# A cross attention that walks each batch twice: row maxima first, then scores in turned form

## The chip, the cores and the metric

One Trainium2 chip, one of its cores. The metric is the device time of one execution in microseconds; the median of three runs of the kernel before is 2220.88 (2214.99 to 2222.03).

## The reference

x is [8, 128, 512], the context [8, 2048, 512], all in float32. The layer is x + cross attention, then x + retention with a gated MLP, then x + a mixture of experts with one expert per row. Only the first concerns the change:

```
q, k, v = layernorm(x) @ wq, ctx @ wk, ctx @ wv      # 16 heads of 32
scores  = q @ k^T + bias(head, s - t)                # [8, 16, 128, 2048]
weights = softmax(scores, axis=-1)                   # over the 2048 context rows
x       = x + (weights @ v) @ wo
```

The bias depends on the distance s - t and is the same for all far distances to the right; the kernel takes that last value off, so only the first 256 context columns carry a bias.

## The kernel before

`query_phase` makes q for all batches, keeps it in SBUF (`q_all`), splits wk and wv into a high and a low part and stores the bias table, 3 MB, to DRAM. It ends when that store has landed. `attention_phase` follows, then `retention_phase`, the MLP, routing and experts, which the change leaves alone.

Attention works on chunks of 512 context rows: `C` = 4 chunks a batch, 32 in all. Heads go in `G` = 4 groups of `HG` = 4; a group fills the 128 rows of TensorE with four times 32. A step is a chunk and a group: two of the chunk's eight projection jobs (`kv_job`; K in jobs 0 to 3, V in 4 to 7; each is twelve 128x512 products, high by high, high by low, low by high) and four heads of everything else.

Per step PE issues, in the order written out in its `run`: `scores` of the group (four heads into four PSUM banks, each head on its own 32 rows), a projection job of the next chunk, `mix` of the group before (probabilities by V, sixteen products), `turn` of two heads (four transposes of 128x128 each), another job, `turn` of two heads. DVE adds the bias (first chunk only, L488), takes each head's maximum over the chunk with its sign turned (L491), and copies half of the projections (L421) and of the turned probabilities (L428) out of PSUM. ACT takes the exponent with the row sum (L387), copies the other half (L359, L366) and makes the high part of the context (L348). POOL makes the low part (L317).

Each chunk has its own maximum, so each of the four outputs of a batch is kept (`outT`) and merged at the batch's end (`tail`): factors from the four maxima and sums, turned by PE (L586), spread over rows by `sel` (L592), multiplied and summed by DVE (L466, L469), then the output projection (L590) and the residual (L460). PE does this between the steps of the next batch's first chunk. The middle of the program is a loop of seven passes on every engine (three chunks of one batch and the first of the next); its turn is a branch.

Order is kept by semaphores. Every engine works through its own instructions in order; SP issues the loads: a 1 MB chunk of the context into one buffer each time POOL is through with it.

Of the kernel before, what the change touches and what calls it, by code (L numbers as in the profile page):

```python
# [35 lines left out]
LAG_HEADS = 8  # L36
SPLIT_PAIRS = (2, 3, 4, 5)
TAIL_AFTER_SCORES = {2: "turn", 4: "w1", 6: "w3"}
TAIL_AFTER_KV = {2: "w0", 4: "w2", 6: "proj"}
TAIL = ("turn", "w0", "w1", "w2", "w3", "proj")  # L40


class Chunk:


    def __init__(self, b, c, first, last):
        self.b, self.c, self.n = b, c, b * C + c
        self.first = first
        self.par = c % 2
        self.tail = c == 0 and not first  # L50
        self.kv_next = not (last and c == C - 1)
        self.split_next = not (last and c >= C - 2)
        self.raw_next = not last
        self.q_next = c == C - 1 and not last


def chunks(part, b):

    if part == "begin":
        return [Chunk(0, 0, True, False)]  # L60
    own = [Chunk(b, c, False, part == "end") for c in range(1, C)]
    return own if part == "end" else own + [Chunk(b + 1, 0, False, False)]


def tail_job(b, what):

    return b * len(TAIL) + TAIL.index(what)


def query_phase(nc, env):  # L70
# [3 lines left out]
    ident, wkv_hi, wkv_lo, q_all = env["ident"], env["wkv_hi"], env["wkv_lo"], env["q_all"]  # L74
    with ExitStack() as ctx:
# [17 lines left out]
        btab = sb("btab", [H, BL])  # L93
        last = sb("last", [H, 1])
# [5 lines left out]
        eps_set = sem("eps_set")  # L100
        moments = sem("moments")
        std_done = sem("std_done")
        rstd_done = sem("rstd_done")
# [8 lines left out]
        bias_last = sem("bias_last")  # L112
        bias_done = sem("bias_done")
        bias_out = sem("bias_out")

        with nc.Block() as block:
            @block.sync
            def _(sp):
# [11 lines left out]
                sp.wait_ge(bias_done, 1)  # L130
                sp.dma_start(env["bias_dram"][:], btab[:].unsqueeze(1).broadcast_to([H, T, BL])).then_inc(bias_out, 16)
                sp.wait_ge(bias_out, 16)

            @block.scalar
            def _(act):
                act.wait_ge(eps_set, 1)
                act.wait_ge(moments, 2 * B)
                act.activation(std[:], mv[:, :, 1], ACT.Sqrt, bias=eps[:]).then_inc(std_done, 1)

                act.wait_ge(wkv_in, 32)  # L140
                for i in range(2 * DC):
                    act.activation(wkv_hi[:, i, :], wkv_raw[:, i, :], ACT.Copy).then_inc(whi_done, 1)
                for k in range(1, 2 * G, 2):
                    act.wait_ge(q_done, k + 1)
                    act.activation(q_all[:, 4 * (k % 2):4 * (k % 2) + 4, k // 2, :],
                                   bank[4 + k % 2][:].rearrange("p (b t) -> p b t", b=4), ACT.Copy).then_inc(q_odd, 1)

            @block.vector
            def _(dve):
                dve.memset(eps[:], LN_EPS).then_inc(eps_set, 1)  # L150
# [3 lines left out]
                for b in range(B):  # L154
                    dve.wait_ge(moments, B + b)
                    dve.bn_aggr(mv[:, b, :], stats[:, b, :]).then_inc(moments, 1)
                dve.wait_ge(std_done, 1)
                dve.reciprocal(rstd[:], std[:]).then_inc(rstd_done, 1)
                dve.wait_ge(rstd_done, 1)
# [5 lines left out]
                dve.tensor_copy(last[:], bank[6][0:H, BL - 1:BL]).then_inc(bias_last, 1)  # L165
                dve.wait_ge(bias_last, 1)
                dve.tensor_scalar(btab[:], bank[6][0:H, 0:BL], last[:], None, ALU.subtract).then_inc(bias_done, 1)
# [36 lines left out]
def attention_phase(nc, env):  # L204

    bank = env["bank"]
    s_bank, t_bank, kv_bank, o_bank = bank[0:4], bank[4:6], bank[6], bank[7]
    ident, wkv_hi, wkv_lo, q_all = env["ident"], env["wkv_hi"], env["wkv_lo"], env["q_all"]  # L210
    with ExitStack() as ctx:
# [6 lines left out]
        raw = sb("ctx_raw", [P, DC, CS])  # L218
        ctx_hi = sb("ctx_hi", [P, 2, DC, CS], F32R)
        ctx_lo = sb("ctx_lo", [P, 2, DC, CS], F32R)  # L220
        k = sb("k", [P, 2, G, CS])
        v = sb("v", [P, 2, ST, D])
        q = sb("q", [P, G, T])
        bias = sb("bias", [P, H, BW])
        prob = sb("prob", [P, LAG_HEADS, CS])
        pT = sb("probT", [P, 2, HG, ST, T])
        oT = sb("outT", [P, C, G, T])
        wo = sb("wo_sb", [P, G, D])
        sel = sb("sel", [P, G, P])
        aT = sb("aT", [P, G, T])  # L230
        prod = sb("prod", [P, C, T])
        fT = sb("fT", [P, C * T])
        fac = sb("fac", [P, C, P])
        negm = sb("negm", [P, C, H])
        rsum = sb("rsum", [P, C, H])
        mneg = sb("mneg", [P, H])
        diff = sb("diff", [P, C, H])
        wexp = sb("wexp", [P, C, H])
        wl = sb("wl", [P, C, H])
        tot = sb("tot", [P, H])  # L240
        rtot = sb("rtot", [P, H])
        x_row = sb("x_row", [P, D])

        ctx_in = sem("ctx_in")
        ctx_hi_done = sem("ctx_hi_done")
        ctx_lo_done = sem("ctx_lo_done")
        kv_mm = sem("kv_mm")
        kv_dve = sem("kv_dve")
        kv_act = sem("kv_act")
        q_in = sem("q_in")  # L250
        s_mm = sem("s_mm")
        biased = sem("biased")
        max_done = sem("max_done")
        exp_done = sem("exp_done")
        t_even = sem("t_even")
        t_odd = sem("t_odd")
        pt_act = sem("pt_act")
        pt_dve = sem("pt_dve")
        o_mm = sem("o_mm")
        o_free = sem("o_free")  # L260
        step = sem("f_step")
        diff_done = sem("diff_done")
        wexp_done = sem("wexp_done")
        fac_done = sem("fac_done")
        tail_mm = sem("tail_mm")
        tail_free = sem("tail_free")
        merged = sem("merged")
        x_ready = sem("x_ready")
        x_stored = sem("x_stored")
        consts_in = sem("att_consts_in")  # L270
        fac_zero = sem("fac_zero")

        def is_zero(x):
            return isinstance(x, int) and x == 0

        with nc.Block() as block:
            @block.sync
            def _(sp):
                sp.sem_inc(x_stored, 16)
                sp.dma_start(raw[:], env["ctxT"][0, :, :, 0:CS]).then_inc(ctx_in, 16)  # L280
                sp.dma_start(bias[:], bass.AP(env["bias_dram"].tensor, T - 1, [[BL - 1, T], [T * BL, H], [1, BW]])
                             ).then_inc(consts_in, 16)
                sp.dma_start(sel[:], env["sel_in"][:]).then_inc(consts_in, 16)
                sp.dma_start(wo[:], env["wo"].rearrange("(c p) n -> p c n", p=P)).then_inc(consts_in, 16)
                for m in range(2):
                    sp.wait_ge(ctx_lo_done, (m + 1) * DC)
                    sp.dma_start(raw[:], env["ctxT"][0, :, :, (m + 1) * CS:(m + 2) * CS]).then_inc(ctx_in, 16)

                def run(part, b):
                    for s in chunks(part, b):  # L290
                        if s.c == 1:

                            sp.wait_ge(x_stored, (s.b + 1) * 16)
                            sp.dma_start(x_row[:], env["x"][s.b]).then_inc(x_ready, 16)
                        if s.raw_next:

                            sp.wait_ge(ctx_lo_done, (s.n + 3) * DC)
# [1441 lines left out]
```

## Time and profile before

| | us |
|---|---|
| median of three runs | 2220.88 |
| the profiled execution | 2213.21 |
| its span, first to last instruction | 2211.4 |
| query phase, to the first load of attention | 54.28 |
| attention, to the first load of retention | 1479.35 - 54.28 = 1425.07 |
| the rest | 732.05 |

| engine | busy us | share of the span |
|---|---|---|
| PE | 1981.5 | 90% |
| PEld | 1507.5 | 68% |
| DVE | 1119.0 | 51% |
| ACT | 929.5 | 42% |
| POOL | 192.9 | 9% |

PE is TensorE's products, PEld its weight loads, which run beside them. Ends of products are modelled, so the step from one start to the next tells more than a duration. A float32 product is issued as two instructions, one in the rounded format and a transpose as one.

### The profile page before, as it was taken

How to read it: one execution, taken by the hardware profiler on the slowest of the kernel's cores; microseconds unless marked ns; L12 is line 12 of the kernel's file. 1: busy time of each engine (PE TensorE's matmuls, PEld its weight loads, DVE VectorE, ACT ScalarE, POOL GpSimd, SP SyncE). 2: the span in 40 equal slices, each digit the busy share in tenths (PEclk: the TensorE clock that was granted, in tenths of full speed). 3: DMA queues.
4: the chain of work that ended last, by engine and by line, in shares of the span. 5: the costliest groups of instructions: out<-in, count | busy, mean ns of one | idle time of the engine just before them, and what ended most of it. 6: DMA issues, size and time to landing. Idle time of an engine off the chain costs nothing. (4 is left out here: it accounts for less than half of the span.)

```text
span 2211.4 us, 38807 instructions
## 1 busy us (share of the span) xinstructions
PE 1981.5 (90%) x14254; PEld 1507.5 (68%) x14254; DVE 1119.0 (51%) x1988; ACT 929.5 (42%) x2159; POOL 192.9 (9%) x188
## 2 busy tenths in 40 slices
PE   6799989989989989999999999947977998499996
PEld 3577767767757757766766766726756786499995
DVE  4255554554554454464564455456575432345553
ACT  1255445535535534544544444423124331066662
POOL 0111111101101100110111011000000000100001
PEclk9999999999999999999999999988999999599998
DMA  7301001000100100001000100021004000899993
GB/s 154 119 25 40 20 30 39 20 30 20 39 30 20 39 24 26 20 29 41 20 20 30 39 20 30 1 79 64 1 1 143 15 1 3 316 349 365 358 353 122
DMA packets 75469, 171.22 MB, mean 77 GB/s; under 512 B 6337, under 2 KB 14833, under 8 KB 70177
## 3 DMA queue, kind: packets, MB, share of 16 engines
q1 hardware_dynamic: 73824, 164.42, 21.6%
q0 software_dynamic: 1472, 4.40, 0.6%
q8 instruction: 120, 1.97, 0.4%
q14 instruction: 53, 0.43, 0.1%
HBM read 152.30 MB, written 16.52 MB: 76 GB/s over the span
## 5 line engine op out<-in xcount | busy, mean ns | idle before, releaser
L387 ACT ACTIVATE prob<-bank,negm 128x512 f32<-128x512 f32 x512 | 346.6, 687 | 224.7 <-DVE negm L491 224.7
L428 DVE COPY probT<-bank 128x512 f32<-128x512 f32 x256 | 177.0, 691 | 487.3 <-PE bank L556 487.2
L491 DVE TENSOR_REDUCE negm<-bank 128x1 f32<-128x512 f32 x512 | 326.8, 685 | 50.8 <-PE bank L548 46.4
L556 PE MATMUL bank<-ident,prob 128*128 128x128 f32 x2048 | 276.3, 278 | 7.3 <-ACT probT L366 5.0
L556 PEld LDWEIGHTS bank<-ident,prob 128*128 128x128 f32 x2048 | 231.4, 141 | 51.6 <-issue 24.9
L317 POOL TENSOR_TENSOR ctx_lo<-ctx_raw,ctx_hi 128x512 fp32r<-128x512 f32 x128 | 164.3, 1286 | 1097.8 <-ACT ctx_hi L348 1097.8
L366 ACT ACTIVATE probT<-bank 128x512 f32<-128x512 f32 x256 | 152.2, 595 | 208.0 <-PE bank L556 208.0
L532 PE MATMUL bank<-ctx_hi,wkv_hi 128*128 128x512 f32 x512 | 154.8, 425 | 14.7 <-ACT ctx_hi L348 12.2
L532 PE MATMUL bank<-wkv_hi,ctx_hi 128*128 128x512 f32 x512 | 155.6, 425 | 3.0 <-DVE v L421 1.6
L548 PE MATMUL bank<-k,q 32*128 32x512 f32 x1024 | 146.6, 642 | 10.9 <-issue 10.9
L1611 PEld LDWEIGHTS bank<-xslotT,w_sb 128*128 128x128 f32 x1280 | 146.0, 194 | 1.9 <-DVE xslotT L1558 1.2
L1611 PE MATMUL bank<-xslotT,w_sb 128*128 128x128 f32 x1280 | 146.2, 277 | 0.8 <-DVE xslotT L1558 0.8
L572 PEld LDWEIGHTS bank<-probT,v 128*32 128x32 f32 x4096 | 105.3, 110 | 56.4 <-issue 52.9
L572 PE MATMUL bank<-probT,v 128*32 128x128 f32 x4096 | 140.2, 278 | 1.0 <-DVE probT L428 1.0
L532 PE MATMUL bank<-ctx_hi,wkv_lo 128*128 128x512 f32 x512 | 140.3, 396 | 0.0
L532 PE MATMUL bank<-ctx_lo,wkv_hi 128*128 128x512 f32 x512 | 139.0, 393 | 1.3 <-POOL ctx_lo L317 1.3
L1534 ACT ACTIVATE w_hi<-w_sb 128x512 fp32r<-128x512 f32 x160 | 87.1, 615 | 124.8 <-PE bank L1624 79.3
L532 PE MATMUL bank<-wkv_lo,ctx_hi 128*128 128x512 f32 x512 | 138.6, 392 | 0.0
L532 PEld LDWEIGHTS bank<-ctx_hi,wkv_hi 128*128 128x128 f32 x512 | 88.5, 193 | 73.0 <-issue 44.2
L532 PE MATMUL bank<-wkv_hi,ctx_lo 128*128 128x512 f32 x512 | 138.0, 391 | 0.0
L532 PEld LDWEIGHTS bank<-wkv_hi,ctx_hi 128*128 128x128 f32 x512 | 87.5, 188 | 59.3 <-issue 43.1
L1566 DVE TENSOR_TENSOR w_lo<-w_sb,w_hi 128x512 fp32r<-128x512 f32 x160 | 99.9, 686 | 40.9 <-ACT w_hi L1534 40.9
(238 smaller groups left out, 2639.0 us busy)
## 6 DMA issues: line engine op xcount, KB each, us to landing
w_sb<-w SPq DMA_DIRECT2D x10, 4096.0 KB, 14.1
w_sb<-w SPq DMA_DIRECT2D x40, 1024.0 KB, 6.4
ctx_raw<-ctxT SPq DMA_DIRECT2D x32, 1024.0 KB, 5.0
slots<-zero_sb SPq DMA_DIRECT2D x17, 256.0 KB, 3.0
bias_scratch<-btab SPq DMA_DIRECT2D x1, 3072.0 KB, 34.2
down_w<-down SPq DMA_DIRECT2D x11, 256.0 KB, 2.6
xslot<-slots SPq DMA_DIRECT2D x11, 256.0 KB, 9.1
b_sb<-b SPq DMA_DIRECT2D x10, 256.0 KB, 6.5
```

The costliest lines, as they stand in the source:

```text
L317: pool.tensor_tensor(ctx_lo[:, par, i, :], raw[:, i, :], ctx_hi[:, par, i, :].bitcast(F32), ALU.subtract).then_inc(ctx_lo_done, 1)
L366: act.activation(pT[:, g % 2, j, :, :], t_bank[0][:].rearrange("p (i t) -> p i t", i=ST), ACT.Copy).then_inc(pt_act, 1)
L387: act.activation(prob[:, h % LAG_HEADS, :], s_bank[j][:], ACT.Exp, bias=negm[:, s.c, h:h + 1], accum_out=rsum[:, s.c, h:h + 1]).then_inc(e ...
L428: dve.tensor_copy(pT[:, g % 2, j, :, :], t_bank[1][:].rearrange("p (i t) -> p i t", i=ST)).then_inc(pt_dve, 1)
L491: dve.tensor_reduce(negm[:, s.c, h:h + 1], sc[:], AX.X, ALU.max, negate=True).then_inc(max_done, 1)
L532: mm = pe.matmul(kv_bank[:], lhs, rhs, start=(c == 0 and n == 0), stop=(c == DC - 1 and n == 2))
L548: pe.matmul(s_bank[j][:], q[rows, g, :], k[rows, s.par, g, :], start=True, stop=True).then_inc(s_mm, 1)
L556: mm = pe.transpose(t_bank[h % 2][:, i * P:(i + 1) * P], prob[:, h % LAG_HEADS, i * P:(i + 1) * P], ident[:])
L572: mm = pe.matmul(o_bank[j * DH:(j + 1) * DH, g * T:(g + 1) * T], v[:, par, i, h * DH:(h + 1) * DH], pT[:, g % 2, j, i, :], start=(g == 0 a ...
L1534: cp = act.activation(w2_hi[:, j, :], w2[:, j, :], ACT.Copy)
L1566: sub = dve.tensor_tensor(w2_lo[:, j, :], w2[:, j, :], w2_hi[:, j, :].bitcast(F32), ALU.subtract)
L1611: mm = pe.matmul(bank[1 + j // 4][:, j % 4 * P:(j % 4 + 1) * P], w1[:, s, c, j * P:(j + 1) * P], xT[:, c, :], start=(c == 0), stop=(c == D ...
```

## The change

Nothing is merged any more. All work is written out as one run of `STEPS` = 145 steps on every engine, without a loop. In step t:

- PE projects K and V of step t (`project`; V goes to the output's bank during the first sixteen steps), and takes the scores of step t-1 as before. DVE takes bias and maximum of them as before. No exponent is taken of them: after a batch's last chunk the minimum over its four chunks (signs turned) is the row's shift.
- Sixteen steps later (`LAG`) the same chunk and group is walked again: `scores_turned` makes the scores with context rows on partitions, sixteen products of 32 rows by 128 columns. DVE adds the shift (L466's form: one operand in PSUM, one in SBUF) and writes `probT` at once; ACT takes the exponent in place, two heads at a time. So K is kept for four chunks and V for five.
- The shift has to lie along the free axis: PE turns the maxima (`spread`, sixteen transposes a batch), ACT copies them. For the first 256 columns POOL adds the shift to a turned bias (`first_shift`), loaded for each group and batch from DRAM, where it is put during the first steps.
- Denominators: POOL adds up the probabilities over context blocks (`add_up`; four sums a step, three in a first chunk), and PE sums over partitions with ones (`sum_up`). For the last batch PE does all of it by products with ones in `mix`.
- The mixes of all four chunks of a batch collect in one bank; `divide` multiplies by the inverted sums, `output` projects.
- Scores of both walks share a ring of five banks in PSUM. ACT alone copies projections; the context comes in slices of 256 KB into two buffers. q goes to DRAM at the end of the query phase and is loaded per batch.

```diff
+RING_BANKS = 5
+LAG = C * G
+LAST_T = B * C * G
+LAST_U = LAST_T - C * G
+STEPS = LAST_T + LAG + 1
+SHIFT_STEP = LAG - 2
...
+def ring_plan():
+    place, user, last, count = {}, {}, {}, 0
+    for t in range(STEPS):
+        for kind, first, n in (("st", HG * (t - LAG), t - LAG), ("s", HG * (t - 1), t - 1)):
+            if 0 <= n < LAST_T:
+                for j in range(HG):
+                    at = count % RING_BANKS
+                    place[kind, first + j] = at
+                    user[kind, first + j] = last.get(at, ("none", 0))
+                    last[at] = (kind, first + j)
+                    count += 1
+    return place, user
...
+sp.wait_ge(bias_step, 2)
+sp.dma_start(env["bias_dram"][:], btab[:].unsqueeze(1).broadcast_to([H, T, BL])).then_inc(stored, 16)
+sp.wait_ge(q_even, G)
+sp.wait_ge(q_odd, G)
+sp.dma_start(env["q_dram"].rearrange("b p g t -> p b g t"), q_all[:]).then_inc(stored, 16)
+sp.wait_ge(stored, 32)
...
+load_ctx(0)
+load_ctx(1)
+load_q(0)
+sp.dma_start(full, bass.AP(env["bias_dram"].tensor, T - 1, [[BL - 1, T], [T * BL, H], [1, BW]])
+             ).then_inc(full_in, 16)
+for m in range(2, DC + 2):
+    load_ctx(m)
+load_bias(0)
+load_bias(1)
+load_q(1)
+load_q(2)
+sp.dma_start(wo[:], env["wo"].rearrange("(c p) n -> p c n", p=P)).then_inc(wo_in, 16)
+for t in range(STEPS):
+    n, g = divmod(t, G)
...
+def low_part(n, i):
+    pool.wait_ge(ctx_hi_done, n * DC + i + 1)
+    pool.tensor_tensor(ctx_lo[:, n % 2, i, :], raw[:, i % 2],
+                       ctx_hi[:, n % 2, i, :].bitcast(F32), ALU.subtract).then_inc(ctx_lo_done, 1)
+def first_shift(i):
+    pool.wait_ge(shift0_in[i % 2], 16 * (i // 2 + 1))
+    pool.wait_ge(shift_out, i + 1)
+    for s in range(2):
+        pool.tensor_tensor(shift0[:, i % 2, :, s, :], shift0[:, i % 2, :, s, :], shift[:, i % G],
+                           ALU.add).then_inc(shift0_done, 1)
+def add_up(u):
+    m, g = divmod(u, G)
+    b, c = divmod(m, C)
+    pool.wait_ge(exp_done, 2 * (u + 1))
+    parts = [pT[:, u % 2, :, i, :] for i in range(ST)]
+    if c == 0:
+        if b:
+            pool.wait_ge(total_mm, (b - 1) * G + g + 1)
+        pool.tensor_tensor(total[:, g], parts[0], parts[1], ALU.add).then_inc(add_step, 1)
+        parts = parts[2:]
+    for i, part in enumerate(parts):
+        pool.wait_ge(add_step, adds_done(u) - len(parts) + i)
+        pool.tensor_tensor(total[:, g], total[:, g], part, ALU.add).then_inc(add_step, 1)
...
+def keep_k(t):
+    n, g = divmod(t, G)
+    act.wait_ge(kv_mm, 2 * t + 1)
+    if n >= C:
+        act.wait_ge(st_mm, HG * (t - LAG + 1))
+    act.activation(k[:, n % C, g, :], kv_bank[:], ACT.Copy).then_inc(kv_out, 1)
+def keep_v(t):
+    n, g = divmod(t, G)
+    act.wait_ge(kv_mm, 2 * t + 2)
+    if n > C:
+        act.wait_ge(o_mm, G * (n - C))
+    act.activation(v[:, n % (C + 1), g, :], (o_bank if t < LAG else kv_bank)[:], ACT.Copy
+                   ).then_inc(kv_out, 1)
+def exponent(u):
+    for j in range(0, HG, 2):
+        act.wait_ge(shifted, HG * u + j + 2)
+        act.activation(pT[:, u % 2, j:j + 2], pT[:, u % 2, j:j + 2], ACT.Exp).then_inc(exp_done, 1)
...
+for t in range(STEPS):
+    n, g = divmod(t, G)
+    if 1 <= t <= LAST_T:
+        keep_v(t - 1)
+    if n < B * C - 1:
+        high_part(n + 1, g)
+    if 0 <= t - LAG < LAST_T:
+        exponent(t - LAG)
+    if t < LAST_T:
+        keep_k(t)
+    i = t - SHIFT_STEP
+    if i >= 0 and i % (C * G) < G and i // (C * G) < B:
+        keep_shift(i // (C * G) * G + i % (C * G))
+    if t in TURN_AT:
+        keep_turned(TURN_AT.index(t))
...
+def shift_scores(u):
+    m, g = divmod(u, G)
+    b, c = divmod(m, C)
+    if u < 2:
+        dve.wait_ge(turned, 2 * G)
+    else:
+        dve.wait_ge(o_mm, u - 1)
+        if u - 2 < LAST_U:
+            dve.wait_ge(add_step, adds_done(u - 2))
+    if c == 0:
+        dve.wait_ge(shift_out, b * G + g + 1)
+        dve.wait_ge(shift0_done, 2 * (b * G + g + 1))
+    for j in range(HG):
+        sc = ring[ring_st(u, j)][:].rearrange("p (i t) -> p i t", i=ST)
+        dve.wait_ge(st_mm, HG * u + j + 1)
+        i0 = 0
+        if c == 0:
+            i0 = 2
+            dve.tensor_tensor(pT[:, u % 2, j, 0:2], sc[:, 0:2], shift0[:, g % 2, j], ALU.add)
+        dve.tensor_tensor(pT[:, u % 2, j, i0:], sc[:, i0:],
+                          shift[:, g, j].unsqueeze(1).broadcast_to([P, ST - i0, T]), ALU.add
+                          ).then_inc(shifted, 1)
...
+def invert(i):
+    dve.wait_ge(total_mm, i + 1)
+    if i % G == 0 and i >= G:
+        dve.wait_ge(wo_mm, i // G)
+    dve.reciprocal(aT[:, i % G, :], misc[:, i % G * T:(i % G + 1) * T]).then_inc(rinv_done, 1)
+def divide(b):
+    dve.wait_ge(o_mm, (b + 1) * C * G)
+    dve.wait_ge(rinv_done, (b + 1) * G)
+    dve.tensor_tensor(aT[:], o_bank[:].rearrange("p (g t) -> p g t", g=G), aT[:], ALU.mult
+                      ).then_inc(o_done, 1)
...
+dve.wait_ge(o_mm, B * C * G)
+dve.wait_ge(wo_mm, B - 1)
+dve.reciprocal(aT[:], kv_bank[:].rearrange("p (g t) -> p g t", g=G)).then_inc(rinv_done, G)
+divide(B - 1)
+residual(B - 1)
...
+def ring_wait(user):
+    if user[0] == "s":
+        pe.wait_ge(max_done, user[1] + 1)
+    elif user[0] == "st":
+        pe.wait_ge(shifted, user[1] + 1)
+def scores(a):
+    m, g = divmod(a, G)
+    b = m // C
+    if a % (C * G) == 0:
+        pe.wait_ge(q_in[b % 3], 16 * (b // 3 + 1))
+    pe.wait_ge(kv_out, 2 * a + 1)
+    for j in range(HG):
+        ring_wait(RING_USER["s", HG * a + j])
+        rows = slice(j * DH, (j + 1) * DH)
+        pe.matmul(ring[ring_s(a, j)][:], q[rows, b % 3, g, :], k[rows, m % C, g, :],
+                  start=True, stop=True).then_inc(s_mm, 1)
+def scores_turned(u):
+    m, g = divmod(u, G)
+    b = m // C
+    for j in range(HG):
+        ring_wait(RING_USER["st", HG * u + j])
+    for i in range(ST):
+        for j in range(HG):
+            rows = slice(j * DH, (j + 1) * DH)
+            mm = pe.matmul(ring[ring_st(u, j)][:, i * T:(i + 1) * T],
+                           k[rows, m % C, g, i * P:(i + 1) * P], q[rows, b % 3, g, :],
+                           start=True, stop=True)
+            if i == ST - 1:
+                mm.then_inc(st_mm, 1)
...
+    if u >= LAST_U:
+        if u == LAST_U:
+            pe.wait_ge(kv_out, 2 * LAST_T)
+        for i in range(ST):
+            for j in range(HG):
+                mm = pe.matmul(kv_bank[j * DH:(j + 1) * DH, g * T:(g + 1) * T], ones[:],
+                               pT[:, u % 2, j, i, :], start=(c == 0 and g == 0 and i == 0),
+                               stop=(c == C - 1 and g == G - 1 and i == ST - 1))
...
+def spread(i):
+    b, g = divmod(i, G)
+    pe.wait_ge(row_max, i + 1)
+    if b == 0 and g == 0:
+        pe.wait_ge(turned_out, 2 * G)
+    elif b == 0:
+        pe.wait_ge(shift_out, i)
+    else:
+        pe.wait_ge(rinv_done, (b - 1) * G + g + 1)
+    for j in range(HG):
+        h = HG * g + j
+        mm = pe.transpose(misc[:, j * T:(j + 1) * T], mneg[:, h:h + 1].broadcast_to([P, P]), ident[:])
+    mm.then_inc(shift_mm, 1)
+def sum_up(i):
+    b, g = divmod(i, G)
+    pe.wait_ge(add_step, adds_done(C * G * (b + 1) - G + g))
+    if g:
+        pe.wait_ge(shift_out, (b + 1) * G + g)
+    elif b:
+        pe.wait_ge(x_done, b)
+    else:
+        pe.wait_ge(shift_out, G)
+    for j in range(HG):
+        mm = pe.matmul(misc[j * DH:(j + 1) * DH, g * T:(g + 1) * T], ones[:], total[:, g, j, :],
+                       start=True, stop=True)
+    mm.then_inc(total_mm, 1)
+def output(b):
+    pe.wait_ge(o_done, b + 1)
+    pe.wait_ge(shift_out, min(b + 2, B) * G)
+    if b == 0:
+        pe.wait_ge(wo_in, 16)
+    for g in range(G):
+        mm = pe.matmul(misc[:], aT[:, g, :], wo[:, g, :], start=(g == 0), stop=(g == G - 1))
+    mm.then_inc(wo_mm, 1)
...
+for t in range(STEPS):
+    if 0 <= t - LAG < LAST_T:
+        scores_turned(t - LAG)
+    if t < LAST_T:
+        project(t, 0)
+    i = t - SHIFT_STEP
+    if i >= 0 and i % (C * G) < G and i // (C * G) < B:
+        spread(i // (C * G) * G + i % (C * G))
+    if t in TURN_AT:
+        turn_bias(TURN_AT.index(t))
+    if 1 <= t <= LAST_T:
+        scores(t - 1)
+    if 0 <= t - LAG - 1 < LAST_T:
+        mix(t - LAG - 1)
+    i = t - TOTAL_STEP
+    if i >= 0 and i % (C * G) < G and i // (C * G) < B - 1:
+        sum_up(i // (C * G) * G + i % (C * G))
+    if t < LAST_T:
+        project(t, 1)
+    i = t - WO_STEP
+    if i >= 0 and i % (C * G) == 0 and i // (C * G) < B - 1:
+        output(i // (C * G))
```

`project`, `mix`, `maxima`, `high_part` and `keep_shift` are as in the kernel before or as told above, with other waits.

## Rows read from the trace of the kernel before

**Rows 1.** Windows: stretch, length, busy (instructions) by engine, granted clock, DMA.

```profile
482.67:656.61 173.94, 165.29 (x1301) 120.42 (x1301) 91.23 (x148) 81.22 (x193) 21.57 (x20) 0.99 0.09 29
1479.35:2211.40 732.05, 615.23 (x3756) 528.55 (x3756) 365.03 (x755) 270.62 (x600) 20.48 (x24) 0.91 0.45 163
```

**Rows 2.** Timeline of PE, one plain step: start us, us, what, idle before.

```profile
666.28 1.14 PE L548 MATMUL bank<-k,q 32*128 32x512 f32 x8
667.36 1.19 PE L532 MATMUL bank<-ctx_hi,wkv_hi 128*128 128x512 f32 x4
...
670.31 1.08 PE L572 MATMUL bank<-probT,v 128*32 128x128 f32 x32
671.33 1.09 PE L556 MATMUL bank<-ident,prob 128*128 128x128 f32 x8
672.17 1.17 PE L532 MATMUL bank<-ctx_hi,wkv_hi 128*128 128x512 f32 x4
...
675.03 1.04 PE L556 MATMUL bank<-ident,prob 128*128 128x128 f32 x8
676.00 0.71 PE L548 MATMUL bank<-k,q 32*128 32x512 f32 x4
```

**Rows 3.** Timeline of PE around the end of a batch and the loop's turn.

```profile
615.99 1.12 PE L592 MATMUL bank<-fT,sel 128*128 128x512 f32 x2 [2.29 <-DVE fT L457]
...
645.74 3.67 PE L590 MATMUL bank<-wo_sb,aT 128*128 128x512 f32 x8 [2.98 <-DVE aT L469]
649.34 1.08 PE L572 MATMUL bank<-probT,v 128*32 128x128 f32 x32
...
656.61 1.14 PE L548 MATMUL bank<-k,q 32*128 32x512 f32 x8 [1.51 <-issue]
```

**Rows 4.** Timeline of PE in the retention stage.

```profile
1594.18 1.17 PE L982 MATMUL bank<-qT,kT 32*128 32x128 f32 x32
1595.29 1.21 PE L972 MATMUL bank<-hT_hi,rw_hi 128*128 128x512 f32 x4
```

**Rows 5.** Timeline of PE in the last chunk of attention.

```profile
1439.60 1.14 PE L548 MATMUL bank<-k,q 32*128 32x512 f32 x8
1440.67 1.08 PE L572 MATMUL bank<-probT,v 128*32 128x128 f32 x32
```

**Rows 6.** Groups by line and form: count, busy us, mean ns, idle before.

```profile
L387 ACT ACTIVATE prob<-bank,negm 128x512 f32<-128x512 f32 x512 | 346.6, 687 | 224.7 <-DVE negm L491 224.7
L491 DVE TENSOR_REDUCE negm<-bank 128x1 f32<-128x512 f32 x512 | 326.8, 685 | 50.8 <-PE bank L548 46.4
L488 DVE TENSOR_TENSOR bank<-bank,bias 128x256 f32<-128x256 f32 x128 | 54.4, 425 | 15.4 <-PE bank L548 15.4
L466 DVE TENSOR_TENSOR prod<-bank,outT 128x512 f32<-128x512 f32 x32 | 22.0, 686 | 11.2 <-PE bank L592 10.5
L905 DVE RECIPROCAL rows<-rows 128x32 f32<-128x32 f32 x1 | 0.4, 352 | 1.1 <-ACT rows L768 1.1
```

**Rows 7.** All of POOL's low parts: ns min/median/max, first and last start us.

```profile
L317 POOL TENSOR_TENSOR ctx_lo<-ctx_raw,ctx_hi x128: 1258/1284/1300, 61.1 to 1385.7; 128x512 fp32r<-128x512 f32 x128
```

**Rows 8.** Timeline of all engines around the start of attention.

```profile
52.24 0.60 ACT L145 ACTIVATE q_all<-bank 128x512 f32<-128x512 f32 x1 [6.27 <-PE bank L199]
...
54.28 0.38 SPq L280 DMA_DIRECT2D ctx_raw<-ctxT  x1
...
62.60 2.08 PE L532 MATMUL bank<-ctx_hi,wkv_hi 128*128 128x512 f32 x4 [10.40 <-ACT ctx_hi L348]
```

**Rows 9.** DMA issues: KB each, median us from issue to landing.

```profile
bias_scratch<-btab SPq DMA_DIRECT2D x1, 3072.0 KB, 34.2
...
bias<-bias_scratch SPq DMA_DIRECT2D x1, 2048.0 KB, 10.9
```

**Rows 10.** Timeline of all engines at the end of attention.

```profile
1470.79 5.33 PE L590 MATMUL bank<-wo_sb,aT 128*128 128x512 f32 x8 [1.93 <-DVE aT L469]
...
1479.35 0.94 SPq L706 DMA_DIRECT2D x_res<-x_scratch  x2
```

More of the change, by code:

```diff
@@ L33, with ring_st, ring_s, adds_done @@
 MT = B * T // P + E
[L36 to L67, printed above, removed]
+RING_BANKS = 5
[4 more added lines that the diff above has]
+SHIFT_STEP = LAG - 2
+TOTAL_STEP = 2 * LAG - G + 1
+WO_STEP = 2 * LAG + 3
+TURN_AT = tuple(range(2, 2 + 2 * G))
+TURNED_KEPT = tuple(range(4, 4 + 2 * G, 2))
+def ring_plan():
[10 more added lines that the diff above has]
+    return place, user
+RING_PLACE, RING_USER = ring_plan()
+def ring_st(u, j):
+    return RING_PLACE["st", HG * u + j]
+def ring_s(a, j):
+    return RING_PLACE["s", HG * a + j]
+def adds_done(u):
+    return ST * (u + 1) - sum(1 for w in range(u + 1) if w // G % C == 0)
 def query_phase(nc, env):
     bank = env["bank"]
-    ident, wkv_hi, wkv_lo, q_all = env["ident"], env["wkv_hi"], env["wkv_lo"], env["q_all"]
+    ident, wkv_hi, wkv_lo = env["ident"], env["wkv_hi"], env["wkv_lo"]
     with ExitStack() as ctx:
@@ L226, in attention_phase @@
+        q = sb("q", [P, 3, G, T])
+        bias = sb("bias", [P, 2, HG, BW])
+        shift0 = sb("shift0", [P, 2, HG, 2, T])
         pT = sb("probT", [P, 2, HG, ST, T])
-        oT = sb("outT", [P, C, G, T])
+        shift = sb("shift", [P, G, HG, T])
+        total = sb("total", [P, G, HG, T])
+        aT = sb("aT", [P, G, T])
         wo = sb("wo_sb", [P, G, D])
[L229 to L232, printed above, removed]
@@ L262, in attention_phase @@
[L262 to L274, printed above, removed]
+        ctx_in = [sem(f"ctx_in{i}") for i in range(2)]
+        q_in = [sem(f"q_in{i}") for i in range(3)]
@@ L285, in _ @@
[L285 to L297, printed above, removed]
-                            b3, c3 = (s.b, s.c + 3) if s.c + 3 < C else (s.b + 1, s.c + 3 - C)
-                            sp.dma_start(raw[:], env["ctxT"][b3, :, :, c3 * CS:(c3 + 1) * CS]).then_inc(ctx_in, 16)
-                        if s.tail:
-                            sp.wait_ge(tail_free, tail_job(s.b - 1, "proj") + 1)
-                            sp.dma_start(env["x_dram"][s.b - 1], x_row[:]).then_inc(x_stored, 16)
@@ L339, in _ @@
-                run("begin", 0)
-                with pool.Fori(0, B - 1) as b:
-                    run("loop", b)
-                run("end", B - 1)
+                def low_part(n, i):
[8 more added lines that the diff above has]
+                                           ALU.add).then_inc(shift0_done, 1)
@@ L506, in _ @@
-                run("begin", 0)
-                with dve.Fori(0, B - 1) as b:
-                    run("loop", b)
-                run("end", B - 1)
-                keep_out(B * C - 1, C - 1)
-                for what in TAIL:
-                    tail(B - 1, what)
+                def shift_scores(u):
[3 more added lines that the diff above has]
+                        dve.wait_ge(turned, 2 * G)
+                    else:
+                        dve.wait_ge(o_mm, u - 1)
[14 more added lines that the diff above has]
+                                          ).then_inc(shifted, 1)
@@ L624, in _ @@
-                run("begin", 0)
-                with pe.Fori(0, B - 1) as b:
-                    run("loop", b)
-                run("end", B - 1)
-                mix(B * C - 1, (C - 1) % 2, G - 1)
-                for what in TAIL:
-                    tail(B - 1, what, B * C * (H // 2))
+                                           v[:, m % (C + 1), i, h * DH:(h + 1) * DH], pT[:, u % 2, j, i, :],
+                                           start=(c == 0 and g == 0 and i == 0),
+                                           stop=(c == C - 1 and g == G - 1 and i == ST - 1))
@@ L633, in retention_phase @@
+                output(B - 1)
 def retention_phase(nc, env):
@@ L1691, in constants @@
     head = np.arange(P) // DH
-    sel = np.zeros((P, G, P), np.float32)
-    for g in range(G):
-        sel[HG * g + head, g, np.arange(P)] = 1.0
     return {
```

500 lines of the change are left out of this document (191 added, 309 removed).

## The prediction

> **What bounds the kernel now.** First the page's head: PE is busy 90% of the span, DVE 51%, ACT 42%, POOL 9%. That is a mean over stages, so the windows view comes next [rows 1]. One pass of the attention loop, four chunks and the end of one batch, takes 173.94 us; PE is busy for 165.29 of it at a granted clock of 0.99 (the 2.4 GHz level), DVE for 91.23, ACT 81.22, POOL 21.57. All that follows attention takes 732.05 us and the change leaves it alone. The chain of waits covers only the end of the run, so PE's own timeline decides. In a plain step, a quarter of a chunk, PE starts each block as the one before it has been issued, with no wait: scores 1.08 us (666.28 to 667.36), a K projection 2.95, the mix 1.02, eight transposes 0.84, a projection 2.86, eight transposes 0.97; together 9.72 us [rows 2]. Twelve steps of a pass go at that pitch, 116.6 us. The other 57.3 us belong to the chunk with the batch's end, 18.4 more than a plain chunk: PE stands 2.29, 2.98 and 1.51 us before a factor product, the output projection and the loop's turn, and issues that work too [rows 3]. Attention is bound by what PE issues; only at a batch's end by waits.
>
> **A plain step after.** The two projections, the scores and the mix stay: 2.95 + 2.86 + 1.08 + 1.02 = 7.91 us [rows 2]. The sixteen transposes go (1.81 us). In their place come sixteen turned-score products of 32 rows by 128 columns, each issued as two instructions. The retention stage has this form, in the same order over the four row groups: 32 instructions, start to next start 1.11 us [rows 4]. The step is 9.02 us, 0.70 less.
>
> A rule that speaks against this is weighed here. By [rows 5] PE goes from scores straight to a mix in 1.07 us, no more than from scores to a projection. The Trainium skill (TensorEngine Tiling (Array Packing), Key Properties) says that changing the tiling mode drains TensorE; the new step changes shape five times, the old one four. If that drain stood beside the pitches, some 0.1 us (the first four matmuls of a projection against later fours), 112 steps would lose 11 us more; the trace has it inside the pitches, so it is not added.
>
> PE also meets more wait instructions (a bank of the ring for every head). No row prices one that is already met; I bound it by 0 and 0.3 us a step and take 0.1.
>
> **What must stay hidden in that step.** From its start: turned scores reach DVE at about 1.2 us; four shift adds have the form of the product with outT, 0.686 us each, so 3.9; ACT's exponent is 1024 wide, between 0.687 and twice that, and its second half ends by 5.3 at the longer; the copy of K (0.60, as q_all's in [rows 8]) by 5.9 [rows 6]. PE wants that copy at 1.11 + 2.95 + 1.08 + 1.02 = 6.16. In the four steps of a first chunk there are eight adds of 0.425: 0.4 us late at worst, and in half of them the new maxima transposes cover it; this lies within the 0.1. The copy of V (0.60) hides under the 1.11 of turned scores. DVE's reductions, four of 0.685, follow its adds: 5.5 us of 9, or 7.8 with the bias adds. If this cover fails, each late tenth costs 11 us over 112 steps.
>
> POOL gets the sums for the denominators. A step has on average one low part, 3.75 sums and half a first shift (two in 4 of 16 steps): 5.25 operations. The nearest row is its 128x512 subtraction, 1258 to 1300 ns over all 128 of them [rows 7]: 6.75 us of 9, with two steps of slack through the probabilities' two buffers. SP's waits all meet work of the same step, and slices are loaded two steps ahead (256 KB, against the old 1 MB).
>
> **A batch.** Sixteen steps of 9.12 are 145.9. Per batch come sixteen transposes of the maxima (as sixteen in [rows 2], 1.9), sixteen sums by ones (32 instructions as in a mix, 1.0) and the output projection, 3.60 issued without a wait [rows 3]. The factor products, merges and their waits go, and the loop's turn, since the program is now one straight run. Together 152.4, against 173.94: 21.5 less.
>
> **The ends.** *Start.* q now goes to DRAM after its last copy, which ends at 52.84; before, the stage closed at 54.28 with the 3 MB bias store (34.2 us, issued at 19.6) [rows 8, 9]. 2 MB cost between 8 (somewhat under the 10.9 of a 2 MB load) and 22.8 (two thirds of the 34.2); I take 11, the nearer row, so attention begins 9.5 us later. There slices 2 and 3 queue behind the whole bias's 2 MB (10.9): first projection some 14.5 us after the stage's start instead of 8.3, +6.2 (0 to 10.9). PE starts at 62.6 + 15.7 = 78.3.
>
> *Fill.* Sixteen steps have projections and scores only: 16 x 6.89 = 110.2, less one scores block, plus 32 bias transposes (3.7), two groups of maxima (0.9), and 3 for the first matmuls (2.08 us for four at the start, 1.19 later [rows 2, 8]): 116.8.
>
> *Steps 16 to 127.* 7 x 152.4 = 1066.8.
>
> *Drain.* Sixteen steps without projections. PE issues 1.11 + 1.02 and once more 1.02 for the sums by ones: 3.15 is the lower bound. All in series, scores, four adds, one exponent and the mix, is 7.3. The ring lets the next turned scores go after three of four adds, which is nearer 3.5; I take 3.8: 60.8, and 2.0 for the last mix.
>
> *End.* The old tail from the output projection to the next stage, 8.6 [rows 10], and before it a reciprocal of 512 columns (32 take 0.352 [rows 6]: between 0.35 and 5.6, I take 3) and a product, 0.7, with handovers 0.3: 12.6.
>
> Sum: 78.3 + 116.8 + 1066.8 + 62.8 + 12.6 = 1337.3 instead of 1479.35 [rows 10], 142 us less. The profiled execution took 2213.2 (span 2211.4), so 2071. It stands 7.7 under the median of the three runs; from the median it would be 2079. I forecast 2074.
>
> **Rivals.**
> 1. *The handovers set the pace* (scores, shift, exponent, copy of K; or a drain in series). For: ACT and DVE work in order, so one late piece delays the copies PE waits for. Against: with the longest bounds the copy is still 0.26 us early. Half a microsecond a step is 56 us, the drain in series 56: 2110 to 2185.
> 2. *POOL becomes the bound, and the kernel slower.* Shifts wait for the sums of two steps before, exponents for shifts, the mix for exponents. It decides from (9.53 / 5.25) 1.8 us an operation, and the time is above the old one from (9.53 + 1.27) / 5.25 = 2.06 us, 60% over its rows; each tenth above adds 59 us, so 2.3 us gives some 2355. For: sums chained on their own semaphore over strided probabilities, and POOL busy three quarters of the time beside DVE, which no row shows. Against: 1300 ns is the most in 128 rows, with DVE half busy [rows 1, 7]. The row's steadiness is what the Trainium skill (SBUF — State Buffer, Who interferes with whom) would have: DVE and GpSimd block each other when a DVE instruction has two SBUF inputs or a two-port mode. The shift adds have one input in PSUM, so by that rule this rival is not driven by DVE, and I give it little.
> 3. *The turned scores don't overlap over the row groups.* Then 32 instructions of 128 columns cost a quarter each of the output projection's 0.45: 3.6 us, a step of 11.5, +280: 2350. Against: [rows 4], the same form.
>
> **How the numbers follow.** PE sets the pace as summed, 0.75; rival 1, 0.14; rival 2, 0.06; rival 3, 0.03; something between that leaves no difference, 0.02. The forecast's own range is 2040 (start +4, drain 3.15, waits nothing) to 2105. Of rival 1 the lower half is taken in, up to 2145. Less than about 0.3% either way could not be told from no change. Faster 0.90, same 0.02, slower 0.08.
>
> **What would show it.** Right: steps 16 to 127 at about 9.1 us with no transposes of probabilities, PE over 95% busy at 0.99 clock, turned scores at 1.1 us per 32, POOL near 70% busy with operations of 1.3 us, retention starting near 1337. Wrong: idle time on PE before a second projection put down to ACT's copy (rival 1), DVE's shifts waiting for POOL or POOL operations of 2 us (rival 2), turned scores at 3 us (rival 3), a first projection after 95 us or drain steps over 5 us.

## The result, and the profile of the changed kernel

The changed kernel takes 2053.86 us (median of 4 runs, 2051.9 to 2056.51), the kernel before 2218.45 in the runs beside it: a ratio of 0.926, 95% interval 0.924 to 0.928. Forecast were 2074 us, range 2040 to 2145. The profiled execution took 2055.4 us (span 2053.6); attention ends at 1320.78 us instead of 1479.35 [rows 10], and all that follows takes 732.8 us as before (732.05 [rows 1]). So the whole gain lies in attention.

The windows view: one batch in the steady part, everything behind the last full step of attention, and the rest. Columns are the stretch, its length, busy time (instructions) of PE, weight loads, DVE, ACT and POOL, granted clock, DMA share, GB/s; it answers to [rows 1].

```profile
1090.23:1241.47 151.24, 151.24 (x1593) 107.65 (x1592) 92.88 (x170) 59.38 (x80) 102.52 (x81) 1.00 0.13 43
1241.47:1320.78 79.31, 64.69 (x1609) 49.81 (x1608) 50.13 (x91) 35.40 (x35) 8.04 (x7) 0.95 0.08 26
1320.78:2053.60 732.82, 616.46 (x3756) 529.45 (x3756) 365.00 (x755) 270.60 (x600) 20.19 (x24) 0.90 0.45 163
```

A batch takes 151.24 us instead of some 173.9, and PE shows no idle time in it, at a clock of 1.00 (2.4 GHz). POOL went from 21.57 us to 102.52 and stays under the batch. PE's timeline of one plain step answers to [rows 2]:

```profile
655.73 1.17 PE L584 MATMUL bank<-q,k 32*128 32x128 f32 x32
656.83 1.20 PE L552 MATMUL bank<-ctx_hi,wkv_hi 128*128 128x512 f32 x4
...
659.77 1.14 PE L572 MATMUL bank<-k,q 32*128 32x512 f32 x8
660.85 1.08 PE L602 MATMUL bank<-probT,v 128*32 128x128 f32 x32
661.86 1.19 PE L552 MATMUL bank<-wkv_hi,ctx_hi 128*128 128x512 f32 x4
...
664.80 1.17 PE L584 MATMUL bank<-q,k 32*128 32x128 f32 x32
```

From start to start: turned scores 1.10, projection 2.94, scores 1.08, mix 1.01, projection 2.94; together 9.07 us instead of 9.72. No transposes are left. The groups view by form (busy us, mean ns of one, idle before) prices what [rows 6, 7] could only bound:

```profile
L369 POOL TENSOR_TENSOR total<-total,probT 128x512 f32<-128x512 f32 x392 | 502.7, 1282 | 231.6 <-ACT probT L411 207.5
L411 ACT ACTIVATE probT<-probT 128x1024 f32<-128x1024 f32 x256 | 271.2, 1060 | 227.4 <-DVE probT L469 214.6
L469 DVE TENSOR_TENSOR probT<-bank,shift 128x512 f32<-128x512 f32 x384 | 238.4, 683 | 216.2 <-PE bank L584 216.2
```

The chain that had to stay hidden, in the timeline of the step that starts at 713.60:

```profile
714.89 2.48 DVE L469 TENSOR_TENSOR probT<-bank,shift 128x512 f32<-128x512 f32 x4 [2.67 <-PE bank L584]
...
716.21 2.25 ACT L411 ACTIVATE probT<-probT 128x1024 f32<-128x1024 f32 x2 [1.39 <-DVE probT L469]
...
718.37 0.58 ACT L398 ACTIVATE k<-bank 128x512 f32<-128x512 f32 x1
...
719.73 1.19 PE L552 MATMUL bank<-wkv_hi,ctx_hi 128*128 128x512 f32 x4
```

ACT's copy of K ends at 718.95, 0.78 us before PE starts on the bank that it frees. The edges, in the timeline of all engines, answer to [rows 8, 10]:

```profile
52.90 0.38 SPq L143 DMA_DIRECT2D q_scratch<-q_all  x1
60.59 0.83 SPq L273 DMA_DIRECT2D ctx_raw<-ctxT  x2
74.73 2.08 PE L552 MATMUL bank<-ctx_hi,wkv_hi 128*128 128x512 f32 x4 [22.54 <-ACT ctx_hi L391]
1307.00 3.36 DVE L528 RECIPROCAL aT<-bank 128x512 f32<-128x512 f32 x1 [3.22 <-issue]
1311.20 6.38 PE L664 MATMUL bank<-wo_sb,aT 128*128 128x512 f32 x8 [4.33 <-DVE aT L505]
1320.78 0.92 SPq L765 DMA_DIRECT2D x_res<-x_scratch  x2
```

### The profile page after: what moved, and what is told of

The parts are those of the page before. It is cut to its first block and busy times, and to the rows that moved or that the text cites. A ratio compares the mean times of both kernels' runs of the same rounds, so it can differ in the third digit from the quotient of the medians.

```text
span 2053.6 us, 40698 instructions
## 1 busy us (share of the span) xinstructions
PE 1886.2 (92%) x17102; PEld 1431.3 (70%) x17102; DVE 1130.7 (55%) x2160; ACT 777.9 (38%) x1295; POOL 804.0 (39%) x641
## 5 line engine op out<-in xcount | busy, mean ns | idle before, releaser
L369 POOL TENSOR_TENSOR total<-total,probT 128x512 f32<-128x512 f32 x392 | 502.7, 1282 | 231.6 <-ACT probT L411 207.5
L469 DVE TENSOR_TENSOR probT<-bank,shift 128x512 f32<-128x512 f32 (+1 forms) x512 | 291.2, 615 | 216.2 <-PE bank L584 216.2
L411 ACT ACTIVATE probT<-probT 128x1024 f32<-128x1024 f32 x256 | 271.2, 1060 | 227.4 <-DVE probT L469 214.6
L405 ACT ACTIVATE v<-bank 128x512 f32<-128x512 f32 x128 | 76.4, 597 | 478.3 <-PE bank L552 478.3
L584 PEld LDWEIGHTS bank<-q,k 32*128 32x128 f32 x4096 | 126.0, 186 | 46.5 <-issue 44.1
L584 PE MATMUL bank<-q,k 32*128 32x128 f32 x4096 | 150.2, 283 | 0.6 <-DVE probT L469 0.5
## 6 DMA issues: line engine op xcount, KB each, us to landing
bias_scratch<-btab SPq DMA_DIRECT2D x1, 3072.0 KB, 34.2
```

Of the source, the lines that this page charges most:

```text
L369: pool.tensor_tensor(total[:, g], total[:, g], part, ALU.add).then_inc(add_step, 1)
L405: act.activation(v[:, n % (C + 1), g, :], (o_bank if t < LAG else kv_bank)[:], ACT.Copy).then_inc(kv_out, 1)
L411: act.activation(pT[:, u % 2, j:j + 2], pT[:, u % 2, j:j + 2], ACT.Exp).then_inc(exp_done, 1)
L469: dve.tensor_tensor(pT[:, u % 2, j, i0:], sc[:, i0:], shift[:, g, j].unsqueeze(1).broadcast_to([P, ST - i0, T]), ALU.add).then_inc(shifted, 1)
L584: mm = pe.matmul(ring[ring_st(u, j)][:, i * T:(i + 1) * T], k[rows, m % C, g, i * P:(i + 1) * P], q[rows, b % 3, g, :], start=True, stop=True)
```

## The experiments

Theory T is the prediction's: in steps 16 to 127 only PE's issue counts. Step lengths below are distances between the starts of the turned scores in PE's timeline; in the changed kernel a batch has ten at 9.07, the steps with transposed maxima or sums between 9.31 and 9.73, and one of 12.51 with the output projection.

**A second set of turned scores.**

```diff
-for i in range(ST):
+for r, i in [(r, i) for r in range(2) for i in range(ST)]:
```

> The changed kernel with the 16 turned score matmuls of each step issued twice into the same columns; nothing else is altered. Theory T (in steps 16 to 127 TensorE's issue is the only bound, every other engine is hidden with room to spare): the step grows by the whole length of a set, 1.10 us in the trace of the changed kernel, 112 x 1.10 = 123, and in the drain between nothing and 16 x 1.1 = 18 more: about 2185 us (2170 to 2200). Rival H (the handovers between the engines set the pace and TensorE's full busy share hides waits of its queue): TensorE has time to spare in the step and takes most of the second set for nothing, under 2100.

2165.4 us (span 2163.6). A plain step takes 9.97 us: 0.90 more, 100 over the full steps and 10.6 behind them. That is 5 us under T's range: the step grew with PE's work, so T's mechanism holds and H falls, but it grew by 0.90 and not 1.10. PE's timeline has both sets as one block of 2.00 us:

```profile
645.76 2.07 PE L584 MATMUL bank<-q,k 32*128 32x128 f32 x64
647.76 1.20 PE L552 MATMUL bank<-ctx_hi,wkv_hi 128*128 128x512 f32 x4
```

So 0.20 us of the first set's 1.10 is not its matmuls. The next run asks what it is.

**The mix in two halves**, the first one inside the K projection.

```diff
 for i in range(3):   # project(t, 0)
     ...
+    if i == 0 and between: between()   # mix, tiles 0 and 1
...
-mix(t - LAG - 1)
+mix(t - LAG - 1, range(ST // 2, ST) if halves else range(ST))
```

> The changed kernel with the first 16 of a mix's 32 instructions issued after the first four matmuls of the K projection and the other 16 where the mix was, in 104 of the 112 full steps. The same instructions, but TensorE changes the shape of its tiles seven times a step in place of five. Theory T2 (a change of shape costs about 0.1 us inside the pitches, which is why a second set of turned scores took 0.90 us and the first 1.10): two changes more, 0.2 us a step, 104 x 0.2 = 21: a split step of 9.27 us in place of 9.07, about 2075 us in all. Rival (changes cost nothing, and the first set's 0.20 us is the start of a set behind a wait, hidden here): 9.07 us, 2054 us, 3 either way.

2095.5 us (span 2093.7). A split step takes 9.48 us, 0.41 more: changes of shape do cost, and twice what T2 said. In PE's timeline the first half takes 0.57 us of an undivided mix's 1.01. The four matmuls of the projection before it take 1.13 us, 1.04 in the undivided step (656.83 to 657.87 there), and those after it 1.04, where a four between its own kind takes 0.91. The step shown is one of those with transposed maxima and sums (10.10):

```profile
656.29 1.20 PE L552 MATMUL bank<-ctx_hi,wkv_hi 128*128 128x512 f32 x4
657.42 0.64 PE L604 MATMUL bank<-probT,v 128*32 128x128 f32 x16
657.99 1.20 PE L552 MATMUL bank<-ctx_hi,wkv_lo 128*128 128x512 f32 x4
659.03 1.08 PE L552 MATMUL bank<-ctx_lo,wkv_hi 128*128 128x512 f32 x4
```

A new block of the same shape costs nothing: during the first sixteen steps of the changed kernel a V projection is followed by the next step's K projection, with other weights and into another bank, and the fours keep their 0.91 us (87.48, 88.39, 89.30):

```profile
85.54 1.20 PE L552 MATMUL bank<-wkv_hi,ctx_hi 128*128 128x512 f32 x4
...
87.48 1.07 PE L552 MATMUL bank<-wkv_hi,ctx_lo 128*128 128x512 f32 x4
88.39 1.07 PE L552 MATMUL bank<-ctx_hi,wkv_hi 128*128 128x512 f32 x4
89.30 1.07 PE L552 MATMUL bank<-ctx_hi,wkv_lo 128*128 128x512 f32 x4
...
91.11 0.60 PE L654 MATMUL bank<-ident,probT 128*128 128x128 f32 x4
91.64 1.14 PE L572 MATMUL bank<-k,q 32*128 32x512 f32 x8
92.71 1.20 PE L552 MATMUL bank<-wkv_hi,ctx_hi 128*128 128x512 f32 x4
```

So the cost goes with the shape and not with a change of weights or of bank. The split also interrupts an accumulation halfway; no run tests that by itself.

**POOL: one more, then three more low parts a step.**

```diff
+for r in range(4):            # 2 in the first of the two runs
+    if r: pool.wait_ge(ctx_lo_done, 4 * (n * DC + i) + r)
     pool.tensor_tensor(ctx_lo[...], raw[...], ctx_hi[...], ALU.subtract).then_inc(ctx_lo_done, 1)
```

> The changed kernel with every low part of the context computed twice on POOL in place of once. Theory T: POOL goes from 107 to about 129 us of the 150.6 of a batch (86%) and stays hidden: 2054 us, 4 either way. Rival P (POOL was the bound, or slows VectorE beside it): up to 1.3 us in each of 112 steps, up to 146 more, 2100 to 2200.

2056.1 us. The batches take 151.25 us each, 0.01 more than they took. Windows of one batch, then the group of the low parts:

```profile
1092.35:1243.60 151.25, 151.25 (x1594) 107.66 (x1593) 92.94 (x170) 59.40 (x80) 119.02 (x94) 1.00 0.13 43
```

```profile
L348 POOL TENSOR_TENSOR ctx_lo<-ctx_raw,ctx_hi 128x512 fp32r<-128x512 f32 x256 | 331.0, 1293 | 107.2 <-ACT ctx_hi L394 92.8
```

> The changed kernel with every low part of the context computed four times on POOL in place of once (one per step; the same result each time). Theory T: POOL needs 107 us of the 150.6 of a batch, so three more operations of 1.30 us in each of 16 steps (62 us, 64 to 67 with the handshakes) put it at 169 to 174: now POOL is the bound, 19 to 24 us more in each of seven batches, 130 to 165 in all: 2185 to 2220 us. Rival P (POOL was the bound already, or slows VectorE beside it): three times 1.3 us in each of 112 steps, 437 us more, about 2490.

2221.6 us (span 2219.8), just above the range. Five of the seven batches take 174.8 to 175.5 us (the first 167.1, the last 170.8), 159 more over the full steps; the fill and start, where the expectation saw no cost, lose 10. Over 190 to 1240 us POOL is busy for 1004.41 of 1050 us (744.68 in the changed kernel), and PE's waits there (what, on whom, us in total, times, longest) name POOL first:

```profile
190.00:1240.00 1050.00, 998.97 (x9552) 684.41 (x9554) 557.07 (x1022) 374.34 (x510) 1004.41 (x791) 0.96 0.17 54
```

```profile
PE bank L555 <- POOL ctx_lo L348: 30.4, 7, 5.6
PE bank L646 <- POOL total L372: 18.3, 20, 2.0
```

These waits are only a part of what PE lost there: its granted clock fell to 0.96, and it needed 998.97 us for 9552 instructions where the changed kernel needs 1049.97 for 11053. The two parts are not separated. The two runs bracket POOL's room: 119 us of work in a batch cost nothing, 168 set the batch at some 175. Its operations keep their length (1293 ns beside a DVE busy for 61%), so rival 2 of the prediction is out.

**DVE: the last head's shift add once more, then three times more.**

```diff
+for r in range(4 if j == HG - 1 else 1):   # 2 in the first of the two runs
+    if r: dve.wait_ge(shifted, 7 * u + j + r)
     dve.tensor_tensor(pT[...], sc[:, i0:], shift[...], ALU.add).then_inc(shifted, 1)
```

> The changed kernel with the shift add of each step's last head computed twice on VectorE in place of once. Theory T: the chain from the shift adds over the exponents to the copy of K grows by 0.65 to 0.7 us in the chunks 1 to 3 and 0.45 in chunk 0, and the copy ends 0.78 and 0.53 us before TensorE wants it, so at most a few steps wait: 2054 to 2066 us. Rival H (the chain is what sets the pace): 0.65 in each of 112 steps, 73 more, about 2127.

2069.1 us (span 2067.3), 3 above the expectation. Plain steps stay at 9.07 to 9.08. Three steps a batch, in which ACT copies the new shifts behind K, grow by 0.28: 6.7 over the full steps. 5.3 come in the drain and behind it, which the expectation had left out, and 1.7 before the first full step, where the added operation does not run yet: in the runs that leave that part as it is, the first full step starts anywhere between 185.1 and 188.5 us. PE's busy time hides most of these waits; the window over the full steps shows 2.2 us of the 6.7 as idle, a busy share of 99.8%:

```profile
187.00:1250.00 1063.00, 1060.80 (x11109) 751.98 (x11112) 719.96 (x1303) 429.58 (x586) 745.28 (x584) 1.00 0.18 59
```

> The changed kernel with the shift add of each step's last head computed four times on VectorE in place of once (the same result each time), so that the exponents of the last two heads, the copy of K behind them on ScalarE and TensorE's projection behind that come later. Theory T: the copy of K ends 0.78 us before TensorE wants it in the 84 steps of the chunks 1 to 3 and 0.53 us in the 28 of chunk 0; three more adds take about 2.0 us (1.35 in chunk 0), so TensorE now waits about 1.25 x 84 + 0.8 x 28 = 127, and VectorE sets the drain, 15 to 20 more: about 2200 us (2150 to 2225). Rival Q (the queues between the engines absorb it, the chain has far more room than its 0.78 us): under 2080. Rival H (the chain is what sets the pace): 112 x 2 = 224 or more, 2280.

2229.6 us (span 2227.8), just above the range. Plain steps take 10.53 (+1.46), those of chunk 0 9.98 (+0.9), those with the shifts' copy 11.46. The wait stands where the chain says, in the timeline of a plain step:

```profile
641.68 0.58 ACT L398 ACTIVATE k<-bank 128x512 f32<-128x512 f32 x1
...
642.31 0.96 PE L555 MATMUL bank<-wkv_hi,ctx_hi 128*128 128x512 f32 x3 [1.38 <-ACT k L398]
```

The copy of K starts 6.95 us after the step (which starts at 634.73) instead of 4.77, 2.18 later; less the 0.78 of cover that makes 1.40. So the cover is real, and a single add nearly uses it up. What I missed: three chained adds take 2.2 and not 2.0, and PE also waits for the shifts' copy, which stands behind K's on ACT. The sum: 150 in the full steps, 25 behind them. Q and H both fall.

**The kernel before, its loop written out.**

```diff
-with pe.Fori(0, B - 1) as b:      # and so on the other four engines
+for b in range(B - 1):
     run("loop", b)
```

> The kernel before with the seven passes of its loop over the batches written out one after the other; nothing else is altered. This is the one part of the change that the change does as well and that has nothing to do with how attention is computed. Theory T (each turn of the loop costs TensorE about 1.5 us between its last instruction of a pass and the first of the next): 7 x 1.5 = 10.5 us less, ratio 0.995. Rival (the branch is hidden or the longer code has to be fetched at the same price): ratio 1.000, or above.

Ratio 0.993 (0.989 to 0.996), so 8 to 25 us less, with single runs between 2188.5 and 2218.6. The loop's turn is gone in the trace: the pass goes on at 656.92 with no idle time where [rows 3] have 1.51 us. (Six such turns show in the kernel before, 1.21 to 2.89 us each and 10.9 together.) But the profiled execution, one of the longer ones (2214.6), gives it back elsewhere. PE's timeline and the window of the output projection:

```profile
645.93 5.37 PE L590 MATMUL bank<-wo_sb,aT 128*128 128x512 f32 x8 [2.98 <-DVE aT L469]
...
656.92 1.14 PE L548 MATMUL bank<-k,q 32*128 32x512 f32 x8
```

```profile
645.00:650.00 5.00, 4.07 (x6) 1.79 (x7) 0.79 (x1) 0.00 (x0) 0.00 (x0) 0.69 0.00 0
```

After the same 2.98 us of idle time the projection took 3.67 us in the kernel before [rows 3], at a clock of 1.00, and 5.37 here, at 0.69 (a mean over stretches at 2.4 and at 1.2 GHz). All seven such gaps here (2.95 to 2.98 us) end this way. In the kernel before both outcomes stand in one execution: five of its seven gaps are followed by 3.67 us, two by a lower clock (0.68 over the second of these rows):

```profile
819.64 6.64 PE L590 MATMUL bank<-wo_sb,aT 128*128 128x512 f32 x8 [2.95 <-DVE aT L469]
...
1172.61 5.37 PE L590 MATMUL bank<-wo_sb,aT 128*128 128x512 f32 x8 [2.98 <-DVE aT L469]
```

Passes are 174.05 us long here; there they take 173.85 to 173.94 where neither a dip nor a long turn falls in, and up to 178.22. Seven dips of 1.7 us make 12 us here, the two there 4.7, so the dips take back most of what the turns gave. They don't explain the whole spread: runs of 2188 to 2193 us have a mean clock of 0.964, runs of 2211 to 2219 us one of 0.953, and the 22 us between them are more than the seven dips. Only one of the longer runs has a trace, so where the shorter ones gain stays open.

**The kernel before without its merging.**

```diff
-TAIL_AFTER_SCORES = {2: "turn", 4: "w1", 6: "w3"}
-TAIL_AFTER_KV = {2: "w0", 4: "w2", 6: "proj"}
+TAIL_AFTER_SCORES = {}
+TAIL_AFTER_KV = {6: "proj"}
```

> The kernel before with the merging of the four chunks left out (the chunks' factors, their turning, the factor products on TensorE, the multiplications and sums); the output projection takes the last chunk's output, so the result is another. Theory T: the end of a batch holds TensorE 18.5 us beyond four plain groups of steps, of which the output projection (3.60) and the turn of the loop (1.5) stay: 13.4 x 8 = 107 less, about 2111 us (2100 to 2125), ratio 0.95. Rival (the merging lay beside the projections, and the gain of the changed kernel comes from the transposes of the probabilities and the waits around them): 30 or less, 2190 or more.

2118.2 us, ratio 0.957 (0.955 to 0.960); attention ends at 1381.97, 97.4 us earlier. The passes take some 161.4 us instead of 173.85: 12.4 each for the merging, against the 13.4 expected. T holds.

**A version that beats both: the changed kernel with shorter edges.**

```diff
-btab[H, BL] stored T times from 16 partitions
+btab[128, BL] (each head eight times), stored 16 times from each
-q_all stored once after its last copy
+q_all stored in three pieces: batches 0 to 3, then 4 to 7 in two halves
-slices 2, 3 of the first chunk behind the whole bias, when raw is free
+slices 2, 3 into x_row and aT, ahead of q and the whole bias
-reciprocal and product of 512 columns, then the output projection
+four times 128 columns, each with its two output matmuls
```

> The changed kernel with its edges shortened, the 112 full steps untouched: the bias table is stored from 128 partitions in place of 16 and the queries in three pieces as they are ready; the third and fourth slice of the first chunk are loaded at once (into tiles that are free until later) ahead of the first queries and the whole bias; the last batch's reciprocals, divisions and output matmuls run one quarter after another. Theory T: TensorE's first projection comes 7 to 11 us earlier (63.5 to 67.5 in place of 74.7 us), the end of attention behind the last step is about 4.5 us shorter (14.0 in the changed kernel), and all of it reaches the end: 11 to 15 us less than the changed kernel, 2039 to 2043. Rival (the start is bounded by bytes, the store of the bias and the queries fill the DMA engines whatever their order): 4 to 6 us less, 2048 to 2050.

2040.0 us (2035.9 to 2040.7), ratio to the kernel before 0.921 (0.919 to 0.923, clear of the changed kernel's interval): 14 us under it by the medians, 11 by the ratios (attention ends 16.7 us earlier in the trace). Two rows of its timeline and one of its DMA issues (KB, us to landing):

```profile
61.54 2.08 PE L575 MATMUL bank<-ctx_hi,wkv_hi 128*128 128x512 f32 x4 [11.51 <-ACT ctx_hi L412]
...
1304.04 0.92 SPq L790 DMA_DIRECT2D x_res<-x_scratch  x2
```

```profile
bias_scratch<-btab SPq DMA_DIRECT2D x1, 3072.0 KB, 10.2
```

PE starts 13.2 us earlier, more than expected, the end is 4.6 shorter, the fill 1.0 longer, and the batches keep 151.24. The rival falls: the start was not bounded by bytes.

## Why the prediction was right, and where its sizes were off

**The bound** held: a batch at 151.24 us with PE busy throughout, growing with PE's work (second set, split mix) and not with POOL's until POOL passes it. **Turned scores** overlap over the row groups, 1.10 us as 1.11 in [rows 4]; rival 3 is out. **Rival 1** has its place, the copy of K, but there are 0.78 us to spare where I had counted 0.26 with the longest bounds, mostly because the exponent takes 1.06 us, not 1.37. In the plain steps of a first chunk 0.53 us are left where I had counted with 0.4 too few.

**Where the gain came from.** Of the 22.6 us that a batch lost (173.85 to 151.24), the run without merging shows 12.4 for merging, [rows 3] 1.5 for the loop's turn; sixteen steps at 0.65 less are 10.4, the transposed maxima and the sums by ones take 2.7 back. That is 21.6; of the rest, 0.16 is the output projection (3.60 to 3.44), and 0.8 are not traced to a cause.

**The terms.** From the traces, predicted and measured: PE's first projection 78.3, 74.7; fill 116.8, 112.6; steps 16 to 127 1066.8, 1054.2; drain 62.8, 65.5; end 12.6, 13.8; sum 1337.3, 1320.8. The 16.5 us between them have these causes.
- Start: the store of q took 7.3 us and not 11, so attention began 6.3 later, not 9.5.
- Full steps: I took 152.4 us for all seven batches. The first one, without an output projection and with neither a mix nor sums in its first step, took 146.69: 4.6 of the 12.6. The others took 151.24, with a step 0.05 shorter, an output projection of 3.44 instead of 3.60, and 2.7 instead of 2.9 for maxima and sums.
- Waits and changes of shape: I put 0.1 us a step for waits already met, a bound that no row or run shows, and nothing for changes of shape, and both were the wrong way round. The second projection takes 2.94 us where [rows 2] had 2.86, because it now stands between two other shapes and no longer between transposes of its own; waits cost nothing that shows. The rule that I weighed and did not add is in the Trainium skill (TensorEngine Tiling (Array Packing), Key Properties): a change of the tiling mode drains TensorE. The trace agrees, with 0.41 us for two changes more. Most of that cost was inside the pitches that I took from rows, as I had argued, but 0.08 us a step was not, close to the 0.1 that I had left out. The two errors nearly cancel (9.07 for 9.12 us); that is luck.
- Fill: projections of neighbouring steps follow each other there without a change of shape, 6.64 us a step (85.54 to 92.71, less 0.53 of transposes) where I took 6.89: 4.0 of the 4.2 us.
- Drain: its steps take 3.4 us, 3.8 forecast, with PE waiting for exponents; but the first two still hold scores and maxima (6.1 and 4.3), the last takes 6.9 to its end, and the seventh batch's output projection (3.6) falls into it, which I had put into the full steps.
- End: the reciprocal took 3.36 us for 3, and the last output projection 6.38 for 5.33 [rows 10], after 4.33 us of idle time instead of 1.93 and at a granted clock of 0.57.

**POOL** was right in size: 102.5 us of a batch (68%) for some 70% forecast, its sums at 1282 ns. By the Trainium skill (SBUF — State Buffer, Who interferes with whom), an addition with one input in PSUM does not block GpSimd; the trace agrees: the sums keep to the 1258 to 1300 ns of [rows 7], with DVE busy for 61% of that time.

## What to carry to other kernels

Where PE issues without a gap, count its instructions in the step after and take their pitches from rows with the same neighbours in shape: a block costs more between two other shapes than beside its own. Test cover by lengthening the hidden operation once and several times; the busy share showed only a third of the first tenths that were lost. Look at the edges when the middle is full: fourteen microseconds lay in a start and an end that no share of the span points to.

## What the runs showed of the hardware

- Two changes of tile shape more in a step (128 by 128, 128 by 32 and back) cost 0.41 us, with the same instructions; between blocks of one shape, with other weights and another bank, the pitch stays 0.91 us for four products.
- The 3 MB store of the bias took 34.2 us [rows 9] from 16 partitions and, in the version with shorter edges, 10.2 us from 128.
- The same gap in TensorE's work has two outcomes within one execution: in the kernel before, gaps of 2.95 to 2.98 us are followed five times by an output projection of 3.67 us at a granted clock of 1.00 and twice by a longer one (5.37 us at 0.68, and 6.64); with the loop written out, all seven are followed by 5.37 us. After 4.33 us without work the last projection of the changed kernel took 6.38 us.
- A reciprocal on DVE takes 3.36 us for 512 columns and 0.95 for 128, where an addition of 512 takes 0.68.
